# Second half of the edge keys brought to all partitions by two broadcast DMAs instead of 24 TensorE transposes

**Trace summary.** How to read it: one execution, slowest core, us unless ns; L and a number is a source line. 1 busy time by engine, 2 the same in 40 slices (tenths; PEclk the granted TensorE clock), 3 DMA queues, 4 the chain that set the end, 5 groups by cost and what they waited for, 6 DMA issues and landing times.

```text
span 604.5 us, 9478 instructions
## 1 busy us (share of the span) xinstructions
PE 583.7 (97%) x3486; PEld 540.2 (89%) x3486; DVE 407.0 (67%) x758; ACT 271.3 (45%) x452; POOL 220.6 (36%) x253
## 2 busy tenths in 40 slices
PE   3999999999999999999999999999989999999996
PEld 2899999999999997778999999888779999888785
DVE  6999996676688668998878643433795333525455
ACT  4433225333354449997245545322364333424211
POOL 5957888875859925666001000000010000000013
PEclk9999999999999999999999999999999999999999
DMA  9996657679985793002546454534163334553002
GB/s 228 318 332 130 124 113 132 124 171 238 250 173 154 118 158 54 2 2 36 122 115 113 111 158 134 172 106 137 36 104 101 110 111 132 165 177 113 1 23 82
DMA packets 109228, 78.24 MB, mean 129 GB/s; under 512 B 46713, under 2 KB 101860, under 8 KB 109184
## 3 DMA queue, kind: packets, MB, share of 16 engines
q1 hardware_dynamic: 95872, 62.21, 38.4%
q0 software_dynamic: 13104, 15.42, 14.7%
q10 hardware_dynamic: 208, 0.03, 0.0%
HBM read 70.68 MB, written 6.96 MB: 128 GB/s over the span
## 4 chain that ended last, share of the span: by engine, by line
PE 83%; DVE 8%; ACT 5%; issue 2%; DMA 1%; SPq 0%; DVEq 0%; ACTq 0%
PE ps L1335 24%; PE ps L1337 24%; PE ps L1336 24%; PE ps L1428 3%; ACT b_hi L735 2%; DVE b_lo L1039 2%; PE ps L1614 1%; PE ps L1629 1%; DMA x_sb<-in_x_dram 1%; DVE stats L910 1%; PE ps L1379 1%; PE ps L1684 1%; DVE x_sb L1215 1%; ACT tmp L728 1%; DVE b_lo L1206 1%
## 5 line engine op out<-in xcount | busy, mean ns | idle before, releaser
L1335 PE MATMUL ps<-a_hi,ring_hi 128*128 128x384 f32 (+1 forms) x320 | 107.4, 336 | 0.5 <-DVE a_lo L953 0.5
L1337 PE MATMUL ps<-a_lo,ring_hi 128*128 128x384 f32 (+1 forms) x320 | 107.0, 334 | 0.0
L1336 PE MATMUL ps<-a_hi,ring_lo 128*128 128x384 f32 (+1 forms) x320 | 106.9, 334 | 0.0
L904 DVE TENSOR_TENSOR ring_lo<-raw,ring_hi 128x1024 fp32r<-128x1024 f32 (+2 forms) x56 | 67.2, 1219 | 54.6 <-ACT ring_hi L597 54.4
L597 ACT ACTIVATE ring_hi<-raw 128x1024 fp32r<-128x1024 f32 (+2 forms) x56 | 57.5, 1046 | 57.7 <-PE ps L1337 57.7
L490 POOL DMA_INDIRECT cells<-rows,place x48 | 74.4, 1550 | 21.3 <-issue 11.3
L897 DVE STREAM_TRANSPOSE ps<-raw 128x1024 f32<-128x1024 f32 x56 | 69.9, 1250 | 0.3
L906 DVE TENSOR_TENSOR ring_lo<-ps,ring_hi 128x1024 fp32r<-128x1024 f32 x56 | 67.2, 1203 | 3.9 <-ACT ring_hi L602 3.9
L1336 PE MATMUL ps<-ring_hi,d_act 128*128 128x512 f32 (+2 forms) x172 | 66.1, 384 | 0.0
L1335 PE MATMUL ps<-b_hi,ring_hi 128*128 128x384 f32 x192 | 64.7, 337 | 0.0
L1337 PE MATMUL ps<-b_lo,ring_hi 128*128 128x384 f32 x192 | 64.2, 334 | 0.0
(11 more groups left out here) (263 smaller groups left out, 1317.0 us busy)
## 6 DMA issues: line engine op xcount, KB each, us to landing
raw<-in_L_gnn_W_dram SPq DMA_DIRECT2D x22, 512.0 KB, 3.6
raw<-in_L_gnn_W_self_dram SPq DMA_DIRECT2D x16, 512.0 KB, 4.1
raw<-in_L_gnn_W_neigh_dram SPq DMA_DIRECT2D x16, 512.0 KB, 3.9
cells<-d_act POOLq DMA_DIRECT2D x24, 192.0 KB, 6.7
raw<-in_L_gnn_wq_dram SPq DMA_DIRECT2D x32, 128.0 KB, 4.5
raw<-in_L_gnn_wiq_dram SPq DMA_DIRECT2D x32, 128.0 KB, 5.7
raw<-in_L_gnn_wk_dram SPq DMA_DIRECT2D x32, 128.0 KB, 2.6
raw<-in_L_gnn_wik_dram SPq DMA_DIRECT2D x32, 128.0 KB, 3.0
```

What stands on the lines that cost most here:

```text
L904: eng.tensor_tensor(d, r, as32(h), ALU.subtract).then_inc(w_lo, 1)
L1335: eng.matmul(out_, l[0], r[0], start=first, stop=False)
L1336: eng.matmul(out_, l[1], r[0], start=False, stop=False)
L1337: return eng.matmul(out_, l[0], r[1], start=False, stop=last)
```

**Old kernel.**

| what | value |
|---|---|
| median of 3 runs | 606.18 us |
| the profiled execution's own time | 606.27 us |
| its span in the profile | 604.5 us |
| PE / DVE / ACT / POOL busy | 583.7 / 407.0 / 271.3 / 220.6 us |
| share of TensorE in the chain that ended last | 83% |
| granted TensorE clock, mean | 0.999 |
| 50 to 60 us: PE, DVE, ACT, POOL busy of 10 us | 10.00, 9.82, 3.33, 7.94 |
| 50 to 60 us: DMA share, GB/s | 0.60, 113 |
| 24 of the 48 key transposes fall into | about 53 to 78 us |

**Reference program.**

```python
mask = jnp.full((N, N), -jnp.inf, dtype=dtype)
mask = mask.at[src, dst].set(w[edge_type - 1])
...
q = x @ wq.T + bq
...
q2 = (q @ wiq.T + biq).reshape(N, H, D).transpose(1, 0, 2)
...
scores = jnp.einsum('hnd,hmd->hnm', q2, k2) * scale + mask[None]
...
agg = jax.ops.segment_sum(msg, edge_dst, num_segments=h.shape[0])      # third layer
...
W = jnp.zeros((OUTDIM, INDIM)).at[row, col].add(nnz_weight)            # fourth layer
```

**Patch.** The keys are also written as one list to DRAM (`key_list`). The rows of steps 6 to 11 are read back with two DMAs on GpSimd's queue, each broadcasting 1536 keys (3 steps) to all 128 partitions of `tmp`; they are issued ahead of scatters 3 and 6. `keys` runs only for steps 0 to 5. `find_same` reads `tmp` from step 6 on, and waits for the broadcast and for the share matmuls of two steps before. From step 6 on, the sums of two steps share a bank, and `fill_rows` treats two steps at once, one step later for the first of them.

```diff
@@ -47,6 +47,9 @@
     STRIPS_0 = N * N // P * CELL // BLANK
     GU = BANK // P
     U_DUPS = G // GU
+    CHUNK = 3
+    U_PAIR = 2
+    U_FAN = U_DUPS // 2
     assert G * GROUP_BITS + LOWEST < 254 and E % P == 0 and N == NT * P and D == 64 and KT == 8
 
     with ExitStack() as ctx:
@@ -91,8 +94,8 @@
         bias = sb("bias", [P, NB])
         idx = sb("idx", [P, 5, G])
         alike = sb("alike", [P, G])
-        last_of = sb("last_of", [P, GU])
-        moved = sb("moved", [P, GU])
+        last_of = sb("last_of", [P, U_PAIR * GU])
+        moved = sb("moved", [P, U_PAIR * GU])
         w_left = sb("w_left", [P, G])
         outside = sb("outside", [P, 1])
         sp = sb("sp", [P, 4, ETYPES])
@@ -126,6 +129,15 @@
             + [prob_own[:, :], cells_own[:, 0:NT * N]]
         side = cells_own[:, NT * N:(NT + 1) * N]
         heads_out = [tmp[:, (2 * NT + j) * N:(2 * NT + j + 1) * N] for j in range(2)]
+
+        key_list = nc.dram_tensor("key_list", [E], F32, kind="Internal")
+        key_rows = [tmp[:, c * CHUNK * BANK:(c + 1) * CHUNK * BANK] for c in range(2)]
+        assert U_DUPS - U_FAN == CHUNK * len(key_rows) and U_FAN % U_PAIR == 0
+
+        def sums_of(u, units):
+            c = u % U_PAIR * 4 * GU if u >= U_FAN else 0
+            bank = 6 + (u // U_PAIR % 2 if u >= U_FAN else u % 2)
+            return ps[:, bank, c:c + 4 * GU * units]
 
         code = [wedge[:, 2, P + j * G:P + (j + 1) * G] for j in range(2)]
         blank = d_act[:, 0:(N * N + P) // P * CELL]
@@ -241,6 +253,8 @@
         turned_small = sem("turned_small")
         small_read = sem("small_read")
         keys_up = sem("keys_up")
+        keys_out = sem("keys_out")
+        keys_in = [sem(f"keys_in{c}") for c in range(2)]
         keys_read = sem("keys_read")
         shares_up = sem("shares_up")
         rows_up = sem("rows_up")
@@ -479,10 +493,21 @@
             eng.wait_ge(landed[3], 16 * QUADS)
             for c in range(1, CHAINS):
                 clear(c)
+            eng.wait_ge(ids_flat, 1)
+            eng.dma_start(key_list[:].rearrange("(g p) -> g p", p=P), stage[:, 4 * P:5 * P]).then_inc(keys_out, 16)
+
+            def fan_keys(c):
+                k0 = (U_FAN + c * CHUNK) * BANK
+                eng.wait_ge(keys_out, 16)
+                eng.wait_ge(t_up, KT)
+                eng.dma_start(key_rows[c], key_list[k0:k0 + CHUNK * BANK].partition_broadcast(P)).then_inc(keys_in[c], 16)
 
             for g in range(G):
                 c, turn = g % CHAINS, g // CHAINS
-                eng.wait_ge(rows_up, g // GU + 1)
+                u = g // GU
+                eng.wait_ge(rows_up, u + 1 if u < U_FAN else U_FAN + (u - U_FAN) // U_PAIR + 1)
+                if g in (CHAINS, 2 * CHAINS):
+                    fan_keys(g // CHAINS - 1)
                 if turn:
                     eng.wait_ge(added[c], 16 * turn)
                 else:
@@ -975,22 +1000,30 @@
             def find_same(u):
                 if u == 0:
                     eng.wait_ge(small_read, 2)
-                eng.wait_ge(keys_up, u + 1)
+                if u < U_FAN:
+                    eng.wait_ge(keys_up, u + 1)
+                    keys = ps[:, 6 + u % 2, :]
+                else:
+                    n = u - U_FAN
+                    eng.wait_ge(keys_in[n // CHUNK], 16)
+                    eng.wait_ge(shares_up, u - 1)
+                    keys = key_rows[n // CHUNK][:, n % CHUNK * BANK:(n % CHUNK + 1) * BANK]
                 for j in range(GU):
                     g = GU * u + j
-                    eng.scalar_tensor_tensor(same_key[:, u % 2, j, :], ps[:, 6 + u % 2, j * P:(j + 1) * P],
+                    eng.scalar_tensor_tensor(same_key[:, u % 2, j, :], keys[:, j * P:(j + 1) * P],
                                              idx[:, 4, g:g + 1], onward[:, :], ALU.is_equal, ALU.mult,
                                              accum_out=alike[:, g:g + 1]).then_inc(keys_read, 1)
 
-            def fill_rows(u):
-                g4 = slice(GU * u, GU * (u + 1))
-                eng.wait_ge(keys_read, GU * (u + 1))
-                link(eng.tensor_scalar(last_of[:, :], alike[:, g4], 1.0, None, ALU.is_equal))
-                link(eng.scalar_tensor_tensor(moved[:, :], idx[:, 4, g4], outside[:, 0:1], last_of[:, :], ALU.subtract,
+            def fill_rows(u, units):
+                g4 = slice(GU * u, GU * (u + units))
+                w = slice(0, GU * units)
+                eng.wait_ge(keys_read, GU * (u + units))
+                link(eng.tensor_scalar(last_of[:, w], alike[:, g4], 1.0, None, ALU.is_equal))
+                link(eng.scalar_tensor_tensor(moved[:, w], idx[:, 4, g4], outside[:, 0:1], last_of[:, w], ALU.subtract,
                                               ALU.mult))
-                eng.tensor_scalar(place[:, g4], moved[:, :], outside[:, 0:1], None, ALU.add)
-                eng.wait_ge(shares_up, u + 1)
-                sums = ps[:, 6 + u % 2, 0:4 * GU].rearrange("p (g a) -> p g a", a=4)
+                eng.tensor_scalar(place[:, g4], moved[:, w], outside[:, 0:1], None, ALU.add)
+                eng.wait_ge(shares_up, u + units)
+                sums = sums_of(u, units).rearrange("p (g a) -> p g a", a=4)
                 eng.tensor_copy(rows[:, g4, 1], sums[:, :, 0])
                 eng.tensor_reduce(rows[:, g4, 2], sums[:, :, 1:4], mybir.AxisListType.X, ALU.add).then_inc(rows_up, 1)
 
@@ -1082,8 +1115,10 @@
                         flip(u + 3, (u + 3) % SLOTS, 16 * QUADS * ((u + 3) // SLOTS + 1))
                         lo_of_unit(u + 2, (u + 2) % SLOTS)
                         turned_out(L, u, o, o % SLOTS)
-                        if 2 <= u < U_DUPS + 2:
-                            fill_rows(u - 2)
+                        if 2 <= u < U_FAN + 2:
+                            fill_rows(u - 2, 1)
+                        elif U_FAN + 2 < u < U_DUPS + 2 and u % U_PAIR:
+                            fill_rows(u - 3, U_PAIR)
                         if 1 <= u <= U_DUPS:
                             find_same(u - 1)
                 elif L == 4:
@@ -1384,9 +1419,11 @@
             def shares_of(u):
                 if u == 0:
                     eng.wait_ge(codes_up, 1)
+                if u >= U_FAN and u % U_PAIR == 0:
+                    eng.wait_ge(rows_up, max(U_FAN, U_FAN + (u - U_FAN) // U_PAIR - 1))
                 eng.wait_ge(keys_read, GU * (u + 1))
                 for j in range(GU):
-                    mm = eng.matmul(ps[:, 6 + u % 2, 4 * j:4 * j + 4], same_key[:, u % 2, j, :],
+                    mm = eng.matmul(sums_of(u, 1)[:, 4 * j:4 * j + 4], same_key[:, u % 2, j, :],
                                     shares[:, GU * u + j, :], start=True, stop=True)
                 mm.then_inc(shares_up, 1)
 
@@ -1548,7 +1585,7 @@
                             turned_unit(L, u, u % SLOTS)
                         if 2 <= u < U_DUPS + 2:
                             shares_of(u - 2)
-                        if 1 <= u <= U_DUPS:
+                        if 1 <= u <= U_FAN:
                             keys(u - 1)
                 elif L == 4:
                     for o in range(KT):
```

**Forecast.** The prediction took TensorE to bound the kernel, with VectorE nearly as full. From 606.2 us it subtracted 2.6 us for the removed transposes, giving 603.6 us, range 602.2 to 605.6.

**Effect.** Change in run time: -0.37%.

| | before | changed |
|---|---|---|
| median of 7 runs | 606.56 us | 604.34 us |
| lowest to highest | 605.72 to 606.89 | 603.48 to 604.81 |
| ratio, 95% interval | | 0.9963 [0.9951, 0.9975] |
| span of the profiled execution | 604.5 us | 601.9 us |

The kernel became faster by 0.37%, about 2.2 us. The forecast was 603.6 us (602.2 to 605.6).

The account below looks back on a forecast made before the run.

Parts of the forecast that it names:

- That TensorE bounds the stretch: From 20 to 80 us TensorE is busy 10.00 us in each 10 us slice and waits on nobody.
- The term of 2.6 us: Gain on TensorE from removing six of twelve groups of key transposes, put between 2.3 and 2.9 us.
- 3 x 0.74 us: On VectorE, pairing spares every second fill_rows, 0.74 us, three times: 2.2 us.
- The 0.4 us by which VectorE was to lag: VectorE's lag of 0.4 us fits in the some 1.4 us before TensorE needs a unit's one-hot matrices.
- reading the keys from SBUF instead of PSUM: The comparison's source memory on VectorE, counted as nothing.
- the first broadcast: Goes out behind the third scatter at about 46 us, first read near 56 us, should just be in time.
- the scatters would come later: GpSimd's scatters go later by two broadcasts; its 6.5 us wait at the masks absorbs a few microseconds' delay.
- the way to the other side: The 0.8 MB broadcast lands 5 us late, VectorE stalls TensorE by 3 to 4 us, giving about 607.5 us.

**Why the prediction was right.**

The main cause is the plain one: from 53 to 79 us TensorE waits for nobody, and six groups of four key transposes no longer pass through it. Each group held it for 0.385 us, together 2.31 us, and behind that stretch everything runs as before, only earlier (522.65 us from there to the end, against 522.52). Putting the 24 transposes back as work that nobody reads, with broadcasts and pairing kept, brought the time back to that of before (ratio 1.000 [0.9991, 1.0009]).

Point by point:

- That TensorE bounds the stretch: right. The time went by exactly what left TensorE.
- The term of 2.6 us: too large by 0.3 us, and this is the step that missed in size. I put it between 2.3 us (the 0.39 us from the first transpose to the next unit) and 2.9 us (with the slow first matmul of the unit, 0.26 us instead of 0.17), and took the middle, arguing that the small share matmuls (the sums of counts and weights that stand just ahead of the transposes) would hardly hide the next weight load. Followed to its end, that argument gives the lower bound, not the middle: if they do not hide it, the slow first start stays. It did stay (0.25 us after the change), so the lower bound was the answer. The sum with 2.3 us would have been 603.9 us from the 606.2 us then known, or 604.2 us from the later median of 606.56, against 604.34 measured. Whether it is the weight load that makes the first start slow, no run shows.
- That VectorE, busy 9.8 of 10 us, would not eat the gain, since the pairing spares it 3 x 0.74 us: right, and the part was needed. With the transposes gone but one call of fill_rows for each step, TensorE waited 0.19 and 0.28 us at the last two share matmuls, and 0.46 of the 2.31 us were lost in the trace; the times (ratios 0.9968 and 0.9963 to the kernel before) are too close to show it. The pairing and the broadcasts together, with the transposes in place, gained nothing. VectorE's lead is the time from its last comparison of a step to the share matmuls that use the result. Before the change it was 1.27 to 1.48 us in steps 6 to 11. After the change it was 1.01 to 1.07 us in the steps ahead of which VectorE had a call of fill_rows, and 1.50 to 1.56 us in those without one. The 0.4 us by which VectorE was to lag is what step 8 lost (1.48 to 1.07 us).
- That reading the keys from SBUF instead of PSUM changes nothing: put in without a reason, and it came true, 348 ns from either. The Trainium skill, "VectorE: DVE Perf Modes", section "Why PSUM operands drop a tier", holds a PSUM operand to the slowest of its modes for fp32; leaving PSUM brought this comparison no faster one.
- That the first broadcast, sent at about 46 us and 8.5 us on its way, would be just in time: it was in time, with a margin that differed from execution to execution. In the changed kernel's own trace it went out at 44.13 us and landed after 6.0 us, 5 us ahead of its first reader. With the transposes put back it landed after 8.7 us, 2.1 us ahead; without the pairing after 9.2 us, 0.9 us ahead. So the way to the other side, a landing 5 us late, did not come up, but one trace with 5 us to spare does not show that it was far.
- That the scatters would come later and that this would be absorbed: right for the end. In the changed kernel's own trace the last scatter began at 128.15 us, against 128.29 before, but that trace is the exception. With the transposes put back, without the pairing, and with only the broadcasts added to the kernel before, it began at 131.89, 133.65 and 131.81 us. GpSimd's wait for VectorE at the masks, 6.45 us before, was 4.58 us in the changed kernel and 2.32, 0 and 0.97 us in those three. In all of them TensorE's time from step 11 to the end stayed within 522.5 to 522.7 us. The delay was absorbed, but one run used up all of the slack that I counted on. Why the changed kernel's own trace had no delay is not shown.

A duration in the profile would have misled: a key transpose has a mean of 279 ns, and 24 x 279 ns is 6.7 us, three times the gain. The Trainium skill, "TensorE: Matmul & The Clock Gate", section "Part 4: PE-mode transpose", has about 275 ns for a 128x128 bf16 transpose within one kernel; the fp32 ones here last nearly the same. But what the engine gives back on removing one is the distance between starts, 96 ns here (0.385 us for four).

**What to carry to other kernels.**

On an engine that waits for nobody, a removed instruction is worth the distance from its start to the next start, less what its neighbour would wait anyway; take that from consecutive starts and not from durations, and do not add the slow start of the next instruction unless a row shows who causes it. When a second engine is 98% busy beside the first, work out its own unit time and its lead over the first: here a lead of 1.2 us lasted for four shortened units without relief of VectorE, and for all six with it. An instruction that repeats in every unit makes a ruler: the distance from the share matmuls of step 5 to those of step 11 came out as 28.56 us in three kernels, where run times scatter by over 1 us. A margin in time is another matter: the landing of one and the same broadcast took 6.0 to 9.2 us in four kernels, so read it in more than one trace before calling it wide.

**What the runs showed of the hardware.**

- Moving 1.5 MB more through the DMA engines cost TensorE nothing measurable in the ruler (28.56 us both ways). With the two broadcasts added to the kernel before, the mean busy share of the DMA engines from 40 to 60 us rose from 1.01 and 0.60 (first and second 10 us) to 1.14 and 1.06, so they were all but full throughout. The first broadcast of 768 KB landed after 6.0, 8.7, 8.8 and 9.2 us in the four kernels that have it, the second after 5.3 to 7.4 us.
- A list of 24 KB written to DRAM behind the queue's clearing transfers took 9.3 us to land in the changed kernel, longer than a broadcast 32 times its size issued 11 us later, and 9.2 to 9.8 us in the three other kernels. The last two clearing transfers, issued just ahead of it, took 9.0 and 9.5 us. That what lies ahead in the queue sets its time fits this, but no run took the clearing transfers away.
- VectorE's period of 4.76 us before the change looked like its own load, at 98% busy; with the transposes and the pairing gone it did the same work in 4.62 to 4.65 us in four of five units.
